# Taking 88 matmuls of zeros out of a one-block MetaFormer kernel, and a new order of steps on four engines

### Which function is being tuned?

```python
# x: (4, 128, 32, 256) = batch, channel, time, frequency
def conv(x):                                   # attention over channels, 8 heads
    xm = mean over time of x transposed
    q, k = xm @ Wq.T + bq, xm @ Wk.T
    w = softmax(q_h k_h^T * scale)             # per head, 128 x 128
    y = w @ v
    s = sigmoid(relu(mean(y) @ W1.T) @ W2.T)
    return y * s
def ffn(t):                                    # all 8 experts on all tokens
    w = softmax(mean over batch(t) @ Wr + br)
    h = relu(bn(t @ W1[e] + b1)); h = relu(bn(h @ W2[e] + b2))
    return sum over e of w[:, e] * (h @ Wo[e] + bo[e])
x = x + conv(layernorm over channels(x))
t = tokens(x)
t = t + ffn(layernorm over time-frequency(t))
```

### Which lines change?

The step `busy` gets an empty list, so that its 88 matmuls are not issued. All other steps stay, with the same instructions; the places of the steps of TensorE, VectorE, ScalarE and GpSimd are new, and with them the order in which each engine takes its steps. No line of the code changes beyond `PLAN`. The tables below are cut: the middle of the long lists, and most lists of VectorE, ScalarE and GpSimd, are left out.

```diff
-    "busy": (0, 1, 2, 3, 4, 5, 6, 7, 8, 9, 10, 11, 12, 13, 14, 15, 16, 17, 18, 19, 20, 21, 22, 23, 24, 26, 27, 28, 29,
-        30, 31, 32, 33, 34, 36, 37, 38, 39, 41, 42, 43, 44, 45, 46, 47, 48, 49, 52, 54, 55, 56, 57, 61, 64, 65, 66,
-        67, 68, 69, 71, 72, 76, 78, 79, 80, 81, 82, 83, 85, 86, 89, 90, 91, 92, 94, 95, 96, 97, 99, 100, 101, 102,
-        103, 106, 107, 108, 109, 110),
-    "sum": (25, 35, 50, 51, 53, 73, 98, 117, 124, 132, 136, 139, 154, 162, 174, 179, 182),
-    "wr_mean": (40,),
-    "proj": (58, 127, 160, 198),
-    "key_rows": (59, 135, 177, 211),
-    "weights_T": (60, 63, 70, 74),
-    "scores": (62, 130, 175, 201),
-    "se1": (75, 140, 183, 216),
-    "se2": (77, 142, 185, 217),
-    "attn_T": (84, 146, 188, 221),
-    "values": (87, 88, 150, 151, 190, 191, 223, 224),
-    "x1_T": (93, 104, 153, 158, 193, 196, 226, 229),
-    "xn_T": (105, 118, 163, 164, 202, 203, 236, 237),
+    "busy": (),
+    "sum": (36, 51, 59, 60, 61, 90, 98, 109, 111, 122, 127, 131, 143, 151, 158, 165, 166),
+    "wr_mean": (50,),
+    "proj": (65, 116, 148, 186),
+    "key_rows": (69, 123, 163, 196),
+    "weights_T": (66, 67, 70, 71),
+    "scores": (68, 119, 156, 192),
+    "se1": (78, 128, 167, 200),
+    "se2": (80, 130, 169, 201),
+    "attn_T": (86, 133, 173, 204),
+    "values": (87, 88, 137, 138, 178, 181, 207, 209),
+    "x1_T": (89, 97, 141, 144, 184, 185, 211, 213),
+    "xn_T": (96, 114, 150, 152, 190, 191, 228, 233),
...
-    "layer3_stored": (252, 254, 255, 260, 261, 265, 268, 270, 274, 275, 282, 283, 289, 290, 296, 298, 303, 307, 321,
-        322, 324, 325, 327, 334, 341, 342, 343, 345, 346, 349, 350, 354, 357, 358, 360, 361),
-    "layer3": (None,) * 36 + (256, 259, 262, 263, 269, 277, 279, 284, 294, 295, 299, 302, 304, 308, 311, 314, 317,
-        320, 323, 331, 337, 347, 348, 352, 355, 362, 363, 364),
+    "layer3_stored": (239, 244, 251, 252, 253, 264, 265, 266, 274, 275, 277, 278, 283, 284, 289, 294, 295, 296, 307,
+        308, 309, 317, 318, 321, 329, 330, 337, 338, 339, 342, 343, 344, 346, 347, 350, 351),
+    "layer3": (None,) * 36 + (241, 245, 247, 257, 258, 263, 267, 268, 273, 282, 290, 291, 292, 300, 301, 302, 314,
+        315, 316, 322, 327, 328, 331, 336, 345, 348, 349, 352),
...
-    "add_experts": (205, 208, 243, 244, 268, 269, 278, 280),
+    "add_experts": (219, 220, 248, 249, 274, 278, 279, 280),
```

### What did one profiled run look like?

The page is one execution under the profiler, slowest core; times in us unless marked ns, Lnnn a source line. Parts: engine busy times, 40 slices in busy tenths (PEclk is TensorE's granted clock), DMA queues, the critical chain, the costliest instruction groups (busy, mean ns, idle before and its releaser), DMA issues.

```text
span 246.0 us, 5049 instructions; the slowest of 8 cores (240.7 to 246.0 us)
## 1 busy us (share of the span) xinstructions
PE 229.0 (93%) x1651; PEld 179.4 (73%) x1651; DVE 199.5 (81%) x508; ACT 168.3 (68%) x423; POOL 141.4 (57%) x190
## 2 busy tenths in 40 slices
PE   8498999999999999999999989799999999399994
PEld 8487879866777886778767765576877777388883
DVE  0676889999998999477554964998999899989883
ACT  2168881588697699968999898564765656157740
POOL 4236432267565646722426445999999999652520
PEclk9979999999999999999999999999999999989999
DMA  7999999806969191000200006940020000100022
GB/s 223 267 310 320 241 331 352 296 23 199 308 199 304 44 288 35 3 0 3 89 0 3 1 0 114 267 128 14 0 86 2 0 0 1 63 25 0 1 85 85
DMA packets 7489, 28.95 MB, mean 118 GB/s; under 512 B 976, under 2 KB 1064, under 8 KB 5544
## 3 DMA queue, kind: packets, MB, share of 16 engines
q1 hardware_dynamic: 7464, 28.64, 37.7%
HBM read 26.51 MB, written 2.13 MB: 116 GB/s over the span
## 4 chain that ended last, share of the span: by engine, by line
PE 60%; DVE 21%; DMA 7%; ACT 6%; issue 4%; SPq 1%; ACTq 0%; DVEq 0%
DMA table_sb<-table 7%; PE ps L746 5%; PE ps L725 5%; PE ps L841 5%; PE ps L749 5%; DVE bn L1159 5%; PE ps L728 4%; PE ps L747 4%; PE ps L726 4%; DVE stored_lo L1324 4%; PE ps L854 3%; PE ps L785 3%; PE ps L780 2%; DVE ps L1331 2%; DVE h_lo L1338 2%
## 5 line engine op out<-in xcount | busy, mean ns | idle before, releaser
L699 POOL TENSOR_TENSOR h<-h,w_buf 128x512 f32<-128x512 f32 x36 | 48.2, 1371 | 4.5 <-ACT w_buf L1120 4.5
L1159 DVE BATCH_NORM_STATS2 bn<-ring 128x6 f32<-128x256 f32 x124 | 43.1, 411 | 8.7 <-DMA ring<-x_pos 8.5
L692 POOL TENSOR_TENSOR h_lo<-h_raw,h_hi 128x512 fp32r<-128x512 f32 x18 | 23.1, 1282 | 26.8 <-ACT h_hi L1077 26.8
L1079 ACT ACTIVATE h_hi<-ps 128x512 fp32r<-128x512 f32 x46 | 27.5, 598 | 14.2 <-PE ps L749 10.3
L1319 DVE SCALAR_TENSOR_TENSOR h_lo<-ps,h_hi 128x512 fp32r<-128x512 f32 x46 | 31.2, 681 | 5.4 <-ACT h_hi L1079 5.1
L703 POOL TENSOR_TENSOR stored_lo<-h,stored_hi 128x512 fp32r<-128x512 f32 x18 | 25.6, 1423 | 15.0 <-ACT stored_hi L1096 14.9
L1096 ACT ACTIVATE stored_hi<-h 128x512 fp32r<-128x512 f32 x36 | 22.4, 632 | 13.2 <-PE ps L785 8.2
L1324 DVE TENSOR_TENSOR stored_lo<-h,stored_hi 128x512 fp32r<-128x512 f32 x18 | 26.2, 1454 | 4.3 <-ACT stored_hi L1096 4.3
L1089 ACT ACTIVATE h<-ps,prm 128x512 f32<-128x512 f32 x36 | 24.5, 687 | 6.2 <-PE ps L749 5.7
L725 PE MATMUL ps<-xn_hi,w_hi 128*128 128x512 f32 x64 | 27.8, 434 | 0.9 <-DVE h_lo L1319 0.9
L746 PE MATMUL ps<-h_hi,w_hi 128*128 128x512 f32 x64 | 28.1, 440 | 0.1
(11 more groups left out here) (159 smaller groups left out, 506.0 us busy)
## 6 DMA issues: line engine op xcount, KB each, us to landing
ring<-x_pos SPq DMA_DIRECT2D x15, 1024.0 KB, 7.2
w_buf<-route_rows SPq DMA_DIRECT2D x12, 256.0 KB, 8.4
x<-x_chan SPq DMA_DIRECT2D x4, 512.0 KB, 11.1
x_own<-x_own_in SPq DMA_DIRECT2D x4, 512.0 KB, 12.9
out<-x SPq DMA_DIRECT2D x8, 256.0 KB, 2.1
ring<-x_pos SPq DMA_DIRECT2D x2, 512.0 KB, 13.9
w_T_sb<-w_T SPq DMA_DIRECT2D x2, 512.0 KB, 15.6
wqk_sb<-wqk_T SPq DMA_DIRECT2D x1, 512.0 KB, 17.3
```

The source lines that it names most:

```text
L699: pool.tensor_tensor(h2[a][:], h2[a][:], w_buf[:, e, columns(j)], ALU.mult).then_inc(stored_weighed, 1)
L1159: op = dve.bn_stats(bn6[:, n % 2, h], chunk_view(k)[:, h].rearrange("p c j -> p (c j)"))
```

### How fast was the old version?

| what | before |
| --- | --- |
| median of 3 runs (lowest to highest) | 244.13 us (243.47 to 244.14) |
| the profiled execution: span of the slowest core, and of all cores | 246.0 us, 240.7 to 246.0 us |
| TensorE busy | 229.0 us (93%) |
| of that, the matmuls of zeros (176 records of 307 ns) | 26.5 us |
| VectorE busy | 199.5 us (81%) |
| ScalarE busy | 168.3 us (68%) |
| GpSimd busy | 141.4 us (57%) |
| granted TensorE clock, mean of the slowest core | 0.984 |

### Faster or slower?

The edit cost 2.5% of the run time.

| what | before | after |
| --- | --- | --- |
| median of 4 runs each (lowest to highest) | 243.89 us (243.47 to 244.14) | 249.81 us (249.43 to 250.19) |
| ratio, 95% interval | 1 | 1.0249 (1.0227 to 1.027) |
| the profiled execution: its own time, spans of the cores | spans 240.7 to 246.0 us | 249.43 us, spans 242.4 to 247.6 us |
| TensorE, VectorE, ScalarE, GpSimd busy, slowest core | 229.0, 199.5, 168.3, 141.4 us | 208.9, 197.6, 165.7, 141.6 us |
| three copies `route_pad`, all 8 cores | 0.4 us | 3.9 us |

The kernel became 5.9 us slower. Executions of the kernel before in which one or more cores came over 4 us behind the others are left out of all comparisons; the profiled execution shown before is of that kind, on its core 3, and the first experiment explains it.

A forecast was written before the change was run, and what follows sets the result against it. Latencies were taken to bound the kernel until about 48 us, then TensorE's nearly gapless work. 2.5 us lost to the clock less 1.4 gained gave 1.1 us later: 245.2 us, between 240.3 and 250.0.

The forecast's parts named there:

- The step that failed: From 160 us on, VectorE and GpSimd are full; the new order shifts waits either way, so nothing was booked.
- The clock: Before the first layers are at full clock, TensorE without zeros runs at half clock: 4 us lost, perhaps 1.5 hidden.
- the term of 2.5 us: Net loss expected from TensorE at half clock in the first entry's chain: 2.5 us.
- The zeros on the chain: Around the table's arrival, removing zeros that the chain waited for gains 2.5 us; 1.4 us net of a sum.
- a sum behind the table: The second sum now stands behind `wr_mean`, which waits for the table: 1.1 us of real work enters the chain.
- The strongest way to the other side: Between 200 and 220 us TensorE is busy only 16.22 us; closing that gap returns about 4 us, ending near 241.2.
- a loss of 1.1 us: Whole kernel: 2.5 us lost to the clock, 1.4 us gained from removed zeros, so 1.1 us later.

The follow-up runs named there:

- the first experiment: The kernel before, in its old order of all engines, with only the 88 matmuls of zeros left out: 250.86 us, ratio 1.0294.

### Why was the prediction wrong in size?

The main cause of the slowdown is a collision in the routing. The new order puts GpSimd's low part of Wo (`wo_lo`, 2.35 us) and its neighbours beside VectorE's three small copies `route_pad`, which pad the experts' weights for TensorE. The copies take 3.9 us instead of 0.4 on every core, and TensorE waits 3.3 us for them. Moving that one step of GpSimd earlier, with nothing else changed, took the copies to 0.57 us and the kernel from 249.81 to 244.84 us, from 5.9 us behind the kernel before to 1.0. The prediction was 245.2 us.

- The step that failed: "From 160 us on VectorE and GpSimd are the full engines; a new order shifts waits there in either direction, and I book nothing." The order was thus booked at nothing, and the routing, between 140 and 155 us, was not looked at at all. The move was to be seen in the full change: `low_wo` goes from GpSimd's place 38 to 41, right behind `xn_first` at 40, and the routing of the last batch entry follows on `xn_first`. What could not be read from the trace of before is the price, since the copies met an idle GpSimd there. On the median core the collision cost 4.3 us (244.85 us against 240.55 with the step moved). Of these, 3.3 us are longer copies. TensorE at half clock after the wait is a likely part of the rest: on core 4 the transposes behind the copies took 1.92 us instead of 1.07 and the layers behind them 0.43 each instead of 0.23, and the six cores on which the clock fell needed 193.6 to 194.5 us from the first layer to the end, the two on which it held 193.0 and 193.1.
- The clock: mechanism right, but hidden on most cores. It was said that without the zeros TensorE would run at half clock in the first entry: sums 1 us, values 1.5, transposes 0.5, first layers 1, less 1.5 hidden, 2.5 us net. The values did rise from 2.05 to 3.3 to 3.8 us, and on core 7 the projection too, from 2.05 to 3.78. But the first layer began at 48.7 to 50.7 us on seven cores, as before, since other engines set the pace there: from the start of the values to the first layer these cores needed 9.3 to 9.4 us with the longer values, and all eight 9.5 with values of 2.05 us among zeros. Core 7, the slowest of the profiled execution, did pay: 14.6 us from the start of the projection to that of the values, against 12.9 to 13.1 on the six cores with the projection at 2.05 us, and 10.9 us from there to the first layer, together some 3 us. With the zeros put back in the new order the kernel took 248.49 us, 1.3 less than without; with `wo_lo` moved by two steps 246.04 against 247.08; with the collision removed, by three steps, 244.77 against 244.84. So the term of 2.5 us was at most 1.3 in the new order and, with the collision gone, 0.07. The mean granted clock did rise with the zeros, from 0.966 to 0.986 over the cores to 0.979 to 1.000, but a clock that no wait ends on is worth little time. The Trainium skill, page "TensorE: Matmul & The Clock Gate", section "What's actually happening", states two levels, 1.2 GHz for an idle TensorE and 2.4 GHz for a busy one; the trace agrees, with the values at 2.05 us among zeros and 3.78 without.
- The zeros on the chain, 2.5 us gained, less 1.1 us for a sum behind the table: neither shows at the end. The chain of before held 3.2 us of zeros ahead of 35 us, not 2.5, with 0.42 us at 24.42 us and 0.22 at 30.35 that were not counted. The chain of after does not pass through the table; it goes through the last chunks and the statistics to the projection, and TensorE has been idle for 1.5 us on core 7 when the selecting matrix of the next sum comes.
- The strongest way to the other side, the gap between 200 and 220 us that a new order might close (4 us, 241.2 us): it was no part of the normal course. One VectorE instruction of 5.73 us, on one core of the profiled execution, made it: a subtraction that took 0.8 us on a core without the stall. The seven other cores of the same execution show TensorE busy for all 20.00 us at clock 1.00. The slowest core was taken for all cores, and TensorE was as full there as VectorE and GpSimd.

In all, 245.2 us had the direction right, and a loss of 1.1 us by a cause that turned out small. The 244.84 us with the step moved is near it by other terms, so it doesn't bear the prediction out.

Open: the 1.0 us between the kernel with the step moved and the kernel before (the four cores that enter the first layer late and then wait for the experts' weights to come back from memory are the likely place). Open as well: why the slowest core of an execution stands further from the median core in the new order, by 3.2 us in the kernel after (248.05 against 244.85), 2.5 with the step moved (243.0 against 240.55) and 1.0 before (242.05 against 241.1). In the profiled execution of after it was core 7, which entered its first layer at 54.5 us, 4 us behind the others: some 3 us by the half clock, as said, and the rest by a projection that began at 29.0 us, against 26.5 to 27.8. But with the zeros put back and the step moved one core still had its values at 3.78 us and entered at 53.4, so the zeros don't rule this out.

### What carries over to other kernels?

When the order on GpSimd changes, lay its long instructions against VectorE's copies, small scalar operations and two-input operations on SBUF, above all in a chain that TensorE waits for: 2.35 us of work off the critical path cost 5.0 of the 5.9 us here, and moving it ahead of three other steps won them back. Before matmuls that only hold the clock are kept or removed, ask which engine ends the waits of that stage. And before a gap in the profile of the slowest core is counted as something to win, look for it on the other cores.

### What did the runs show of the hardware?

A VectorE instruction can wait for more than one GpSimd instruction. Each of the three 128x64 copies in the routing went through at the end of the GpSimd instruction that was running. But in the kernel with the old order and no zeros `stored_lo` (a subtraction of two 128x512 operands) waited from 208.08 us past the ends of five GpSimd instructions that ran back to back, and took 5.72 us instead of 0.8; it ended only once GpSimd was idle. That was so on two of eight cores, and on one of eight in the kernel before, while the others passed in 0.8 us. The Trainium skill, page "SBUF — State Buffer", section "Who interferes with whom", states that the pair is held for one whole instruction and that an operation with two SBUF inputs contends too; the contention agrees, the length of the wait differs, and the 5.72 us decide. What determines which core is caught is not known from these runs. Not every VectorE instruction waits: those with one operand in PSUM (`h_lo<-ps,h_hi`, 0.69 us) kept their time beside the same run of GpSimd.

The granted clock does not tell every slow stretch. In the kernel after, the 16 matmuls of the projection took 3.78 us on core 7 at a granted clock of 0.50, and the same 3.78 us on core 6, where the granted clock reads 1.00; at full clock they took 2.05 us. So the length of the matmuls is to be looked at as well.
